# A four-layer attention chain: another order of the second layer's slot, and the last feed-forward stage prepared beside the second attention

**Profile.** One profiled execution on the slowest core, in us unless ns is written; L12 is line 12 of the kernel. 1 busy time (PEld: TensorE's weight loads), 2 busy tenths in 40 slices (PEclk: granted clock), 3 DMA queues, 4 the chain that ended last, 5 costly groups with the idle time before them and its releaser, 6 DMA issues.

```text
span 1345.6 us, 19711 instructions
## 1 busy us (share of the span) xinstructions
PE 1176.2 (87%) x7092; PEld 848.6 (63%) x7112; DVE 746.4 (55%) x1576; ACT 626.5 (47%) x1151; POOL 452.0 (34%) x435
## 2 busy tenths in 40 slices
PE   5887786798988869999899799997998999984888
PEld 3765564455554446777688467766886566763667
DVE  5666652566556542444576566654666565636443
ACT  1556463165554553554677333323775223325443
POOL 4566666242221022110444132233442233223222
PEclk8888788699998989999899899998999999997999
DMA  8000005676654010100122100000332000000000
GB/s 276 4 1 1 1 3 102 90 100 92 105 77 54 33 65 1 54 1 0 56 90 90 57 1 0 1 0 1 94 105 91 12 0 1 1 1 0 17 17 32
DMA packets 37814, 58.09 MB, mean 43 GB/s; under 512 B 13398, under 2 KB 30390, under 8 KB 35414
## 3 DMA queue, kind: packets, MB, share of 16 engines
q1 hardware_dynamic: 35510, 56.04, 18.6%
q10 hardware_dynamic: 2208, 0.79, 0.2%
HBM read 47.30 MB, written 9.27 MB: 42 GB/s over the span
## 4 chain that ended last, share of the span: by engine, by line
PE 58%; DVE 7%; ACT 2%; issue 2%; POOL 1%; DMA 0%; SPq 0%; DVEq 0%; ACTq 0%; POOLq 0%
PE ps L1103 8%; PE ps L1128 8%; PE ps L1014 7%; PE ps L907 6%; PE ps L977 4%; PE ps L1025 3%; PE ps L1035 3%; PE ps L978 2%; PE ps L804 2%; PE ps L1119 2%; PE ps L1130 1%; PE ps L1099 1%; DVE nm L1643 1%; PE ps L771 1%; PE ps L1042 1%
## 5 line engine op out<-in xcount | busy, mean ns | idle before, releaser
L1643 DVE TENSOR_REDUCE nm<-ps 128x1 f32<-128x320 f32 x256 | 115.7, 486 | 70.1 <-PE ps L771 67.2
L2146 POOL TENSOR_TENSOR p<-p,sm 128x1024 f32<-128x1024 f32 x32 | 60.9, 1902 | 221.7 <-DVE sm L1882 221.7
L1103 PE MATMUL ps<-g,hT 128*128 128x512 f32 x256 | 126.8, 619 | 0.8 <-issue 0.2
L2131 POOL TENSOR_TENSOR wl<-bun_m,wh 128x512 fp32r<-128x512 f32 x64 | 85.6, 1340 | 122.9 <-ACT wh L1175 122.8
L1128 PE MATMUL ps<-v,pT 128*128 128x256 f32 x512 | 118.9, 385 | 2.3 <-ACT pT L1175 1.5
L1128 PEld LDWEIGHTS ps<-v,pT 128*128 128x128 f32 x512 | 94.6, 190 | 21.0 <-ACT pT L1175 9.4
L1178 ACT ACTIVATE pT<-ps 128x512 f32<-128x512 f32 x160 | 85.2, 603 | 46.7 <-PE ps L785 36.2
L1175 ACT ACTIVATE pT<-ps 128x512 f32<-128x512 f32 (+1 forms) x144 | 74.1, 559 | 57.3 <-PE ps L956 26.1
L771 PE MATMUL ps<-ks,qs 97*128 97x320 bf16 x256 | 77.6, 320 | 25.2 <-DVE nm L1643 16.0
L977 PE MATMUL ps<-wb,hid_high 128*128 128x512 f32 x256 | 96.4, 414 | 0.0
L1178 ACT ACTIVATE p<-p 128x1024 f32<-128x1024 f32 (+1 forms) x64 | 68.1, 1064 | 45.0 <-DVE p L1874 36.2
(11 more groups left out here) (252 smaller groups left out, 2951.2 us busy)
## 6 DMA issues: line engine op xcount, KB each, us to landing
bun_m<-in_heads SPq DMA_DIRECT2D x32, 586.0 KB, 3.7
ks<-k_parts SPq DMA_DIRECT2D x48, 160.0 KB, 7.7
qs<-q_parts SPq DMA_DIRECT2D x48, 128.0 KB, 7.0
q_parts<-qp SPq DMA_DIRECT2D x8, 384.0 KB, 11.4
k_parts<-kp SPq DMA_DIRECT2D x8, 384.0 KB, 10.2
w<-in_w SPq DMA_DIRECT2D x2, 1024.0 KB, 7.5
xr<-in_x SPq DMA_DIRECT2D x1, 2048.0 KB, 20.6
out<-xr SPq DMA_DIRECT2D x16, 128.0 KB, 1.7
```

The lines of the kernel that those rows point to most:

```text
L1103: mm(ps[:, 2 * t + c, :], hT[t][:, kt, :], g3[:, kt, bass.ds(b, 1), c * 512:(c + 1) * 512], start=kt == 0, stop=False)
L1643: v.tensor_reduce(nm1[i % 2][:, t, h:h + 1], ps[:, u % 2, 0:KEYS1], X, ALU.max, negate=True).then_inc(D1t["maxima"].sem, 1)
L2131: g.tensor_tensor(wl3[m % 2][:, cols], bun[m % BUNS][:, cols], wh3[m % 2][:, cols].bitcast(F32), ALU.subtract).then_inc(GH["low"].sem, 1)
```

**Starting point.**

| what | before |
| --- | --- |
| median of the runs | 1352.55 us |
| the profiled execution | 1347.39 us, span 1345.6 us |
| TensorE (PE) busy | 1176.2 us, 87% of the span |
| VectorE (DVE) busy | 746.4 us, 55% |
| ScalarE (ACT) busy | 626.5 us, 47% |
| GpSimd (POOL) busy | 452.0 us, 34% |
| share of the chain that ended last, by engine | PE 58%, DVE 7%, ACT 2%, POOL 1% |
| PE busy in 290 to 400 us (second layer's attention) | 99.09 of 110 us, granted clock 0.98 |
| PE busy in 1130 to 1160 us (second attention) | 29.75 of 30 us, granted clock 1.00 |
| PE busy in 1200 to 1346 us (its end and the last feed-forward stage) | 113.05 of 146 us, granted clock 0.91 |

**Reference program.**

```python
def _L1_xattn_ref(x, latents, attention_mask, ...):   # x: context, latents: rows of the first layer
    h = concatenate([x, latents], axis=1)
    q = (latents @ q_w + q_b).reshape(b, k_len, NH, DH)
    kv = (h @ kv_w + kv_b).reshape(b, p + k_len, NH, DH, 2)
    kmat, v = (kv[..., 0], kv[..., 1])
    attn = einsum('bkhd,bnhd->bhkn', q, kmat) / DH
    attn = softmax(where(full_mask, attn, -inf))
    attn_out = einsum('bhkn,bnhd->bkhd', attn, v).reshape(b, k_len, H)
    attn_out = attn_out @ out_w + out_b + residual
    out = rmsnorm(attn_out, postnorm_w)
    out = gelu(out @ mlp_w1 + mlp_b1) @ mlp_w2 + mlp_b2
    return out + residual
...
def _forward(x, xf_1, xf_2, ...):                     # the fourth layer
    x = x + _cross_attention(_layer_norm(x, ln1_scale, ln1_offset), xf_1, ...)
    x = x + _cross_attention(_layer_norm(x, ln2_scale, ln2_offset), xf_2, ...)
    h = _layer_norm(x, ln_mlp_scale, ln_mlp_offset)
    h = gelu(h @ w_fc1 + b_fc1, approximate=False) @ w_fc2 + b_fc2
    return x + h
```

**Modification.** The moves of SLOT get another order, with the same counts of each move. The first chunk's preparation for the last feed-forward stage is taken out of the start of that stage and spread over the last eight tiles of the second attention: `feed` names, for a tile of the attention, which preparing moves follow it. N normalises a tile of rows (VectorE, with a root on GpSimd), T turns it on TensorE and ScalarE by way of PSUM bank 6, A and a split a quarter of the first weights (ScalarE, VectorE), X and x split the turned rows (VectorE, GpSimd), C and c split a quarter of the second weights (VectorE, GpSimd). TensorE goes on to the first product without waiting for the last rows; that wait now stands after the second product. A hunk that lays the stage's tiles in SBUF in another order is left out here.

```diff
@@ -401,6 +409,22 @@
 
+
+
+        FEED = 8
+
+        def feed(a, i, k):
+
+            s = 2 * i + k - FEED
+            if not a or s < 0:
+                return []
+            out = [("N", s), ("A", s)] if s < QC else []
+            out += [("T", s - 1), ("a", s - 1)] if 1 <= s <= QC else []
+            out += [("X", 0)] if s == QC else []
+            out += [("x", 0)] if s == QC + 1 else []
+            out += [("C", s - QC), ("c", s - QC)] if QC <= s < QC + 4 else []
+            return out
+
         def settle(eng):
@@ -435,8 +459,8 @@
 
-        SLOT = ("U U V U U Q U h U q U K U U k N U n P U P U P U P U P U B0 B1 b0 U P U P U V P U P U b1 P U h "
-                "T P U P U t V P U P U W P U h J w j P U P U P U P U P U U V M h m r").split()
+        SLOT = ("U U k h K U U V U U Q U q U P U P U N U P U n P U P U B0 U P U B1 b0 U P P U V b1 U P U P P U P U T U t P U P P "
+                "U U J h h U P U V j U U W w P U U P r m V M P P h").split()
         assert [SLOT.count(x) for x in "UPVh"] == [UNITS, QUADS * PIECES, QUADS, QUADS]
@@ -885,11 +909,12 @@
 
-            def mlp_turn(i, t):
+            def mlp_turn(i, t, bank=None):
                 wait(DM[1]["normed"], i, t)
-                wait(AM[1]["xc"], i, t - 2)
+                wait(AM[1]["xc"], i, t - (2 if bank is None else 1))
+                bank = 6 + t % 2 if bank is None else bank
                 for kt in range(KT):
-                    last = tr(ps[:, 6 + t % 2, kt * P:(kt + 1) * P], hnm[t % 2][:, kt * P:(kt + 1) * P], ident)
+                    last = tr(ps[:, bank, kt * P:(kt + 1) * P], hnm[t % 2][:, kt * P:(kt + 1) * P], ident)
                 last.then_inc(EM[1]["turned"].sem, 1)
@@ -980,12 +1005,12 @@
             def mlp_products(m, w):
-                if m:
-                    for t in range(QC):
-                        mlp_turn(0, t)
                 for i in range(NCH):
                         mlp_up(m, w, i, f)
+                        if m and i == 0 and f == 1:
+                            pe.wait_ge(D3t["rows"].sem, attn_end(D3t["rows"], 1))
+                            pe.wait_ge(A3["copied_b"].sem, attn_end(A3["copied_b"], 1))
                         if m and i + 1 < NCH and 2 <= f < 2 + QC:
@@ -1093,6 +1118,9 @@
                     wait(D3t["bias_read"], i, k - 1)
+                    for move, tile in feed(a, i, k - 3) if k >= 3 else feed(a, i - 1, k - 1):
+                        if move == "T":
+                            pe.wait_ge(AM[1]["xc"].sem, AM[1]["xc"].at(0, tile))
                     if first and k == 1:
@@ -1137,6 +1165,11 @@
                         rows_out(i, k, 0)
+                        for move, tile in feed(a, i, k):
+                            if move == "T":
+                                if k + 3 < left:
+                                    wait(A3["normed"], i, k + 3)
+                                mlp_turn(0, tile, bank=6)
                         rows_out(i, k, 1)
@@ -1165,8 +1198,7 @@
                 attend(a)
-            pe.wait_ge(D3t["rows"].sem, attn_end(D3t["rows"], 1))
-            pe.wait_ge(A3["copied_b"].sem, attn_end(A3["copied_b"], 1))
+            pe.wait_ge(D3t["shifted_bias"].sem, attn_end(D3t["shifted_bias"], 1))
             mlp_products(1, m3)
@@ -1324,11 +1356,11 @@
 
-            def mlp_columns(i, t):
+            def mlp_columns(i, t, bank=None):
                 wait(EM[1]["turned"], i, t)
                 for kt in range(KT):
-                    last = copy(xc3[:, kt, t * P:(t + 1) * P], ps[:, 6 + t % 2, kt * P:(kt + 1) * P],
+                    last = copy(xc3[:, kt, t * P:(t + 1) * P], ps[:, 6 + t % 2 if bank is None else bank, kt * P:(kt + 1) * P],
                                 pvec("lnm_o", kt), pvec("lnm_s", kt))
@@ -1364,14 +1396,15 @@
+            def mlp_weights(m, w, n):
+                cols = slice(n * F // 4, (n + 1) * F // 4)
+                copy(w["wa"][0][:, :, cols], w["raw_a"][:, :, cols]).then_inc(AM[m]["wa_high"].sem, 1)
+
-                act.wait_ge(loaded, 32)
-                for n in range(4):
-                    cols = slice(n * F // 4, (n + 1) * F // 4)
-                    copy(w["wa"][0][:, :, cols], w["raw_a"][:, :, cols]).then_inc(AM[m]["wa_high"].sem, 1)
-                if m:
-                    for t in range(QC):
-                        mlp_columns(0, t)
+                if m == 0:
+                    act.wait_ge(loaded, 32)
+                    for n in range(4):
+                        mlp_weights(m, w, n)
@@ -1476,8 +1509,16 @@
                             normed(i, k + 3)
+                        for move, t in feed(a, i, k):
+                            if move == "T":
+                                mlp_columns(0, t, bank=6)
                         if k + 2 < left:
                             weights(i, k + 2)
+                        for move, n in feed(a, i, k):
+                            if move == "A":
+                                act.wait_ge(dma_m3, 32)
+                                act.wait_ge(E3["scores"].sem, E3["scores"].at(B + 3, 1))
+                                mlp_weights(1, m3, n)
 
@@ -1504,8 +1545,6 @@
                 attend(a)
-            act.wait_ge(E3["out"].sem, attn_end(E3["out"], 1))
-            act.wait_ge(D3t["rows"].sem, attn_end(D3t["rows"], 1))
             mlp_gelu(1, m3, dma_m3, ACT.Gelu)
@@ -1727,20 +1766,24 @@
+            def mlp_up_low(m, w, n):
+                cols = slice(n * F // 4, (n + 1) * F // 4)
+                wait(AM[m]["wa_high"], 0, n)
+                v.tensor_tensor(w["wa"][1][:, :, cols], w["raw_a"][:, :, cols], w["wa"][0][:, :, cols].bitcast(F32), ALU.subtract
+                                ).then_inc(DM[m]["wa_low"].sem, 1)
+
+            def mlp_down_high(m, w, n):
+                f = slice(2 * n, 2 * n + 2)
+                v.tensor_copy(w["wb"][:, f, 0, :], w["raw_b"][:, f, :]).then_inc(DM[m]["wb_high"].sem, 1)
+
-                dve.wait_ge(loaded, 32)
-                if m:
-                    for t in range(QC):
-                        mlp_normed(0, t)
-                mlp_input_high(m, w, 0)
-                for n in range(4):
-                    cols = slice(n * F // 4, (n + 1) * F // 4)
-                    wait(AM[m]["wa_high"], 0, n)
-                    v.tensor_tensor(w["wa"][1][:, :, cols], w["raw_a"][:, :, cols], w["wa"][0][:, :, cols].bitcast(F32), ALU.subtract
-                                    ).then_inc(DM[m]["wa_low"].sem, 1)
-                for n in range(4):
-                    f = slice(2 * n, 2 * n + 2)
-                    v.tensor_copy(w["wb"][:, f, 0, :], w["raw_b"][:, f, :]).then_inc(DM[m]["wb_high"].sem, 1)
+                if m == 0:
+                    dve.wait_ge(loaded, 32)
+                    mlp_input_high(m, w, 0)
+                    for n in range(4):
+                        mlp_up_low(m, w, n)
+                    for n in range(4):
+                        mlp_down_high(m, w, n)
@@ -1898,6 +1941,16 @@
                         residual(i, k)
+                        for move, t in feed(a, i, k):
+                            if move == "N":
+                                mlp_normed(0, t)
+                            elif move == "a":
+                                mlp_up_low(1, m3, t)
+                            elif move == "X":
+                                mlp_input_high(1, m3, 0)
+                            elif move == "C":
+                                dve.wait_ge(dma_m3, 32)
+                                mlp_down_high(1, m3, t)
 
@@ -2100,16 +2153,17 @@
+            def mlp_down_low(m, w, n):
+                f = slice(2 * n, 2 * n + 2)
+                wait(DM[m]["wb_high"], 0, n)
+                g.tensor_tensor(w["wb"][:, f, 1, :], w["raw_b"][:, f, :], w["wb"][:, f, 0, :].bitcast(F32), ALU.subtract
+                                ).then_inc(GM[m]["wb_low"].sem, 1)
+
-                if m:
-                    for t in range(QC):
-                        mlp_root(0, t)
-                mlp_input_low(m, w, 0)
-                for n in range(4):
-                    f = slice(2 * n, 2 * n + 2)
-                    wait(DM[m]["wb_high"], 0, n)
-                    g.tensor_tensor(w["wb"][:, f, 1, :], w["raw_b"][:, f, :], w["wb"][:, f, 0, :].bitcast(F32), ALU.subtract
-                                    ).then_inc(GM[m]["wb_low"].sem, 1)
+                if m == 0:
+                    mlp_input_low(m, w, 0)
+                    for n in range(4):
+                        mlp_down_low(m, w, n)
@@ -2158,6 +2212,13 @@
                             weights(i, k + 2)
+                        for move, t in feed(a, i, k):
+                            if move == "N":
+                                mlp_root(0, t)
+                            elif move == "x":
+                                mlp_input_low(1, m3, 0)
+                            elif move == "c":
+                                mlp_down_low(1, m3, t)
 
```

(7 more changed lines are left out.)

**Outcome.** Faster: a run takes 3.5% less time than it did.

The changed kernel takes 1304.26 us (median of four runs, 1304.02 to 1306.39) against 1351.63 us before (1350.60 to 1352.86): a ratio of 0.9653, 95% interval 0.9636 to 0.9669, so 47.4 us less in the medians. The profiled executions are 1347.39 and 1304.02 us, their spans 1345.6 and 1302.2 us; the 43.4 us between the spans are what the traces can account for.

What follows compares the result with a forecast made beforehand. TensorE was taken to set the pace in both places. About 9 us from the slot's waits and 11 us from the preparation made 20 us together, giving 1332.5 us, range 1319 to 1346 us.

Steps and rivals of the forecast that it cites:

- about half of those 20 us: Second layer's attention: the new slot order saves 9 us of TensorE's 16.0 us waits for maxima and 4.0 us for turned heads.
- the product and the arithmetic: Second layer's slot: a values product goes between projection and residual arithmetic, where one TensorE wait is 1.38 us.
- The preparation: Last feed-forward stage, prepared during the second attention: 13.4 + 2 - 1.6 - 2.8 = 11 us gained.
- The largest term: Between second attention and last feed-forward stage: 13.4 us of only turning four tiles goes; the first product follows at once.
- The cost in the attention: Second attention: four turns of about 0.4 us (1.6 us), plus normalisation delays of about 0.7 us in four tiles (2.8 us).
- the normalisation's round trip to GpSimd: Second attention: normalising with this trip may exceed the free 1.9 us delay per tile in four tiles, about 0.7 us each.
- The 2 us for the stage itself: Last feed-forward stage: the 3.79 us wait for the second chunk's first normalised tile shortens by 2 us, VectorE having no weights to split.
- The strongest way to the other side: Fed moves delay softmax 2 us in eight tiles (16 us), slot waits grow by half: about 1365 us; slower chance 0.06.

**Why the prediction was right about the direction and wrong about the size.**

The forecast was 1332.5 us, 20 us less than before, with a range down to 1319 us; measured were 1304.26 us, 47 us less. Faster was right; the size was not, and 21 of the 27 us of the miss lie in one term.

**Main cause.** In the second layer's attention TensorE waited for VectorE: a unit's scores reuse the PSUM bank of the unit two before, and VectorE was late with that unit's maximum, because units stood close together (a maximum takes 486 ns) and because 1.74 us of residual arithmetic stood ahead of maxima with only short products on TensorE. The new order lays long products of TensorE beside that work. A slot (one batch's list of moves, from one output projection to the next) falls from 29.51 to 25.25 us, of which TensorE is busy 25.02 us. With the new order alone the kernel took 1320.77 us, about 30 us less.

**The failed step: "about half of those 20 us" for the slot.** The forecast listed TensorE's waits for row maxima (16.0 us) and for turned heads (4.0 us) and counted on 9 us of them; nothing was set down for TensorE's busy time or its clock. The term measured 30 us. The list was the wrong basis: in the traces the stage is 30.9 us shorter, and 15.8 us of that are busy time of the same 1937 products (247.81 to 232.00 us), which a list of waits does not hold. The terms one by one:
- The listed waits: 12 of the 20 us went (7.2 and 0.8 us are left), so halving was not far off over the stage. In a full slot nearly all of them went, 2.97 us before and 0.23 us after, with ScalarE's among them. The residual's arithmetic was tried both ways: putting one projection beside it in the old order takes 1.37 us from the slot (1340.41 us in all), and leaving it only short products in the new order brings a wait of 1.82 us back (1324.96 us in all, about 21 us more). The other waits were not tried one by one.
- Waits also hid in the busy time. The same products kept TensorE busy 26.41 us of a slot before and 25.02 us after, at the upper clock in both: 1.4 us a slot. With maxima that read half of the columns (321 ns) the old order's busy time falls to 25.57 us, so some 0.8 us of that are the pace of the maxima; what the rest waits for was not tried apart.
- The clock. From 270 to 430 us the mean granted clock was 0.98 before and is 1.00 after. A slot before lasted 30.91 us where the clock fell to its lower level, 1.2 GHz, behind the idle time, and 29.51 us where it did not; 1.4 us for each of three such falls. The Trainium skill's page "Perfetto Trace Analysis", section "Matmul Optimizations", says that the matmul engine scales its power with its use, so that products should be issued back to back; the trace agrees in the mean, 0.98 with the waits and 1.00 without. But only three of the six waits of 1.38 us were followed by a fall, and with the half maxima none of the waits of 1.21 us was.

**A step that was right: the product and the arithmetic.** The prediction named the values product that comes to stand before the residual's arithmetic, and the 1.38 us wait there. That is what the runs found, a third of the 4.26 us of a slot. Moving the arithmetic alone was not enough: put behind a run of units instead of ahead of it, next to the normalisation, it made the kernel slower, 1362.87 us, since the wait came back as 1.80 us at the next slot's first units.

**The preparation: forecast 11 us, measured 14.5 us** (1336.35 us with it alone). The largest term, 13.4 us of TensorE time between the attention and the stage, was right: the traces show 13.8 us less from the attention's last product to the stage's first. The cost in the attention was put at 4.4 us and is 3.0 us (the changed kernel is 27.9 us ahead before the first fed tile and 24.9 us at the attention's last product). The forecast named the normalisation's round trip to GpSimd as what delays, and it does, but not by way of GpSimd's weights, which were still 1.0 us early: what TensorE waited for, 0.85 us in two tiles, was VectorE's copy out of the bank that the turns share, which comes behind the normalisation. The 2 us for the stage itself, forecast from a shorter wait for the second chunk, measured 4.7 us (121.7 to 117.0 us), and not from that: this wait is shorter (2.85 instead of 3.79 us), but the stage's idle time in all is not (19.8 and 20.6 us). The busy time of the same products is 4.9 us shorter, at a granted clock of 0.99 in place of 0.94. The forecast had left the clock out there too.

**Not foreseen: 3.4 us lost** between the second layer's feed-forward stage and the first cross-attention, with a granted clock of 0.94 in place of 0.96. The run with the preparation alone, whose program up to there has the old order, shows the same loss, so the new order is not needed for it.

The strongest way to the other side, that the fed moves hold up the softmax in all eight tiles and that the slot's waits grow, did not come about. That waits can grow is shown by the arithmetic put behind the run of units: that single move cost about 12 us (ratio 1.0085).

**What to carry to other kernels.**

Where engines walk one list in order, look for the consumer's longest piece of work that frees no buffer, and put the producer's longest product that needs no buffer from it at the same time. Count with that work what follows it in a row: here 1.74 us of arithmetic beside a projection of 1.89 us brought no wait, and 4.2 us, with the normalisation right behind, outlasted two products of 1.50 us. When sizing such a gain, do not add up the listed waits alone: compare the starts of neighbouring instructions with the closest pair of the same kind in the trace, since short waits hide in the busy time, and compare the busy time of the same products, and the granted clock behind idle time, over the whole stage. Preparation for a stage can be spread over the tiles of the stage ahead at little cost when TensorE sets the pace there and the other engines are half idle, here 3.0 us for 13.8 us.

**What the runs showed of the hardware that was not expected.**

Some of VectorE's instructions from SBUF to SBUF took longer while GpSimd was at work on SBUF. The rounding of a quarter of the weights, alone and beside GpSimd's multiplication, in the timeline of the kernel after:

```profile
1172.99 1.90 POOL L2200 TENSOR_TENSOR p<-p,sm 128x1024 f32<-128x1024 f32 x1 [4.30 <-DVE sm L1925]
...
1173.37 1.80 DVE L1777 CAST wb<-bun_m 128x512 fp32r<-128x512 f32 x1
...
1179.76 0.42 DVE L1777 CAST wb<-bun_m 128x512 fp32r<-128x512 f32 x1
```

Alone it takes 0.42 us; issued 0.38 us into the 1.90 us multiplication it takes 1.80 us and ends 0.28 us behind it. The subtraction that makes the weights' low part shows the same, 0.68 us alone and 2.07 us from 1163.65 on, beside a multiplication from 1163.26 to 1165.16. The Trainium skill's page "SBUF — State Buffer", section "SBUF: two separate sides", says that VectorE and GpSimd share one pair of ports, which a VectorE instruction needs in a two-port mode, or with two SBUF inputs against a GpSimd instruction that reads SBUF; whichever starts first holds the pair for its whole instruction, and the other waits it out. The trace agrees with 1.80 against 0.42 us and 2.07 against 0.68 us; which mode the rounding ran in, no run here shows. The trace names no wait of TensorE for either. In the two fed tiles where it lost 0.85 us, the normalisation's last step took 0.81 us beside GpSimd instead of 0.41 us, a part of the delay there.
